# Order of weight loads, grouping of the layer-norm statistics and queue of the X loads in a macaron block

**Trace summary.** How to read it: one execution, slowest core, us unless ns; L and a number is a source line. 1 busy time by engine, 2 the same in 40 slices (tenths; PEclk the granted TensorE clock), 3 DMA queues, 4 the chain that set the end, 5 groups by cost and what they waited for, 6 DMA issues and landing times.

```text
span 4522.7 us, 54216 instructions; the slowest of 8 cores (4505.5 to 4522.7 us)
## 1 busy us (share of the span) xinstructions
PE 3596.9 (80%) x15712; PEld 1467.3 (32%) x15712; DVE 2163.5 (48%) x5160; ACT 907.3 (20%) x1481; POOL 399.8 (9%) x652
## 2 busy tenths in 40 slices
PE   1589899998989899545655542699989898999999
PEld 1234333333334333222222111233333343433333
DVE  4454453635354454534344454646353544545353
ACT  2021203031211203211112212030302112030302
POOL 1001010101010010010000001001010101101000
PEclk9889999999999999777777675899999999999999
DMA  4111111212021110010000002011120211111111
GB/s 141 38 33 52 33 52 33 59 31 80 19 66 45 40 47 1 24 47 29 28 24 1 1 18 75 10 33 57 33 79 18 69 43 43 52 33 52 38 33 75
DMA packets 142095, 190.33 MB, mean 42 GB/s; under 512 B 11624, under 2 KB 69096, under 8 KB 141808
## 3 DMA queue, kind: packets, MB, share of 16 engines
q1 hardware_dynamic: 98304, 102.79, 7.8%
q10 hardware_dynamic: 43504, 84.09, 6.1%
HBM read 178.44 MB, written 8.39 MB: 41 GB/s over the span
## 4 chain that ended last, share of the span: by engine, by line
PE 63%; DVE 22%; issue 7%; ACT 3%; DMA 3%; DVEq 1%; POOL 0%; ACTq 0%; POOLq 0%; SPq 0%
PE psp L122 40%; PE psb L122 21%; DVE SCR L383 10%; DVE SCR L379 1%; DVEq L79 1%; DMA STG<-fo 1%; DVE ARN L455 1%; DVE VH L386 1%; DVE SCR L198 1%; DVE SCR L196 1%; ACT ARN L227 1%; PE pbb L234 1%; DMA X<-x 1%; DVE SC L827 0%; DVE SC L830 0%
## 5 line engine op out<-in xcount | busy, mean ns | idle before, releaser
L122 PE MATMUL psp<-WB,ARN 128*128 128x512 bf16 x4096 | 952.6, 380 | 19.5 <-DVE ARN L455 19.5
L411 ACT ACTIVATE EXPT<-psp 128x512 bf16<-128x512 f32 x704 | 415.1, 597 | 2291.4 <-PE psp L122 2263.5
L473 DVE SCALAR_TENSOR_TENSOR X<-psp,X 128x512 f32<-128x512 f32 x512 | 353.8, 691 | 420.1 <-PE psp L122 420.0
L122 PEld LDWEIGHTS psp<-WB,ARN 128*128 128x128 bf16 x4096 | 371.7, 98 | 500.5 <-issue 99.9
L122 PE MATMUL psb<-WA,XN 128*128 128x512 bf16 x2048 | 484.2, 384 | 53.4 <-DVE SCR L383 53.3
L122 PE MATMUL psp<-WA,XN 128*128 128x512 bf16 x2048 | 484.3, 384 | 42.5 <-DVE SCR L383 42.0
L439 DVE TENSOR_TENSOR CTXH<-psb,SC 128x512 bf16<-128x512 f32 x64 | 44.3, 692 | 818.9 <-PE psp L122 603.9
L122 PE MATMUL psp<-QH,KH 128*128 128x512 bf16 x1024 | 407.8, 417 | 4.9 <-DVE X L473 4.9
L383 DVE SCALAR_TENSOR_TENSOR SCR<-psp,GTM,SCR 128x128 f32<-128x128 f32 x896 | 314.2, 351 | 106.1 <-DVE SCR L383 15.3
L383 DVE SCALAR_TENSOR_TENSOR SCR<-psb,GTM,SCR 128x128 f32<-128x128 f32 x896 | 314.2, 351 | 105.0 <-DVE SCR L383 19.7
L122 PE MATMUL psb<-EXPT,VH 128*128 128x512 bf16 x704 | 288.2, 409 | 89.6 <-DVE SCR L383 81.7
(11 more groups left out here) (109 smaller groups left out, 2451.0 us busy)
## 6 DMA issues: line engine op xcount, KB each, us to landing
STG<-fv SPq DMA_DIRECT2D x256, 256.0 KB, 2.8
STG<-fo ACTq DMA_DIRECT2D x256, 256.0 KB, 2.8
STG<-fq_t SPq DMA_DIRECT2D x32, 256.0 KB, 2.7
STG<-fk_t SPq DMA_DIRECT2D x32, 256.0 KB, 2.7
y<-X ACTq DMA_DIRECT2D x16, 512.0 KB, 5.0
X<-x SPq DMA_DIRECT2D x8, 512.0 KB, 16.2
X<-x ACTq DMA_DIRECT2D x8, 512.0 KB, 17.2
STG<-wo_t ACTq DMA_DIRECT2D x16, 256.0 KB, 2.8
```

Of the source, the lines that this page charges most:

```text
L122: eo.matmul(o, l, r, start=s, stop=p, skip_group_check=True),
L411: eo.activation(o, i_, AF.Exp, scale=SCALE_FFN),
L473: eo.scalar_tensor_tensor(o, a, 0.5, x, ALU.mult, ALU.add),
```

**Timings so far.**

| | value |
|---|---|
| time before, median of 2 runs | 4594.74 us (4570.53 and 4618.95) |
| profiled execution, its own time | 4525.41 us |
| its span on the slowest core | 4522.7 us (cores 4505.5 to 4522.7) |
| TensorE matmul busy | 3596.9 us, 80% |
| VectorE busy | 2163.5 us, 48% |
| ScalarE busy | 907.3 us, 20% |
| GpSimd busy | 399.8 us, 9% |
| chain that ended last | PE 63%, DVE 22%, issue 7%, ACT 3%, DMA 3% |

**Reference program.**

```python
x = x + 0.5 * ffn(layernorm(x))   # SwitchHead attention
x = x + attn(layernorm(x))        # gated linear attention (GLA)
x = x + 0.5 * ffn(layernorm(x))

# ffn: 8 heads, 8 experts for value and output, top 2 of 8 by sigmoid
gate_v = top2_gate(sigmoid(x @ sel_v.T)); gate_o = top2_gate(sigmoid(x @ sel_o.T))
q = x @ q_w.T; k = x @ k_w.T
v = sum over e of (x @ v_w[h, e]) * gate_v[h, e]
ctx = softmax(q @ k.T / sqrt(128)) @ v
out = sum over h, e of (ctx * gate_o[h, e]) @ o_w[h, e]

# attn: q = silu(x Wq.T), k = x Wk.T, v = x Wv.T, decays from cumlogsumexp(k),
# state S += k v, o = q S * scale; RMS norm of o, times gate * sigmoid(gate),
# gate = x Wg1.T Wg2.T; result o @ Wo.T
```

**Modification.** It does four things: the layer norm finishes the statistics of all 16 tiles in one group instead of two groups of 8; in the FFN the first head's `fq_t` and `fk_t` pieces come ahead of `fo`; in the GLA stage the first two heads' `wq_t`, `wk_t`, `wv_t` pieces come ahead of `wo_t`; and all 16 loads of X are issued by SyncE instead of alternately by SyncE and ScalarE.

```diff
 def emit_ln(kb, B):
     ...                       # bn_stats and bn_aggr of all 16 tiles, unchanged
-    for G in range(2):
-        i0 = 8 * G
-        mv = LNS[:, 2 * i0:2 * i0 + 16].rearrange("p (i k) -> p i k", k=2)
-        va = LNS[:, 32 + i0:40 + i0]
-        rall = [("LNS", i) for i in range(i0, i0 + 8)]
+    mv = LNS[:, 0:32].rearrange("p (i k) -> p i k", k=2)
+    va = LNS[:, 32:48]
+    rall = [("LNS", i) for i in range(NT)]
     # add eps (DVE), Ln and Exp (ACT), copy, multiply, negate (DVE):
     # before once for each 8 tiles, after once for all 16
...
-        for i in range(i0, i0 + 8):
+    for i in range(NT):
     # normalize (ACT), 8 transposes (PE), copy to XN (DVE), unchanged

 def emit_ffn(kb, B, din, ld):
     ld.run(pieces, q="sp", ceng="gp")          # fv of head 0
-    ld.run(w_contig_pieces(din["fo"], 0, 8192, B["WB"], 0, [("WB",)]), q="act", ceng="gp")
     ld.run(w_head_slice_pieces(din["fq_t"], B["QKW"], 0, 0, [("QKW",)])
            + w_head_slice_pieces(din["fk_t"], B["QKW"], 1024, 0, [("QKW",)]),
            q="sp", ceng="gp")
+    ld.run(w_contig_pieces(din["fo"], 0, 8192, B["WB"], 0, [("WB",)]), q="act", ceng="gp")

 def emit_gla(kb, B, din, ld):
-    ld.run(w_contig_pieces(din["wo_t"], 0, 8192, WB, 0, [("WB",)]), q="act", ceng="gp")
...
     ld.run(qkv_pieces(0), q="sp", ceng="gp")
     ld.run(qkv_pieces(1), q="sp", ceng="gp")
+    ld.run(w_contig_pieces(din["wo_t"], 0, 8192, WB, 0, [("WB",)]), q="act", ceng="gp")

 def build_program():
             for i in range(NT):
-                kb.op("sp" if i % 2 == 0 else "act",
-                      lambda eo, d=B["X"][:, i * D:(i + 1) * D],
+                kb.op("sp", lambda eo, d=B["X"][:, i * D:(i + 1) * D],
                       s=din["x"].ap()[:, i * D:(i + 1) * D]: eo.dma_start(d, s),
                       reads=[], writes=[("X", i)], tag="dx")
```

More of the change, by code:

```diff
@@ new lines, in emit_ln @@
+    mv = LNS[:, 0:32].rearrange("p (i k) -> p i k", k=2)
+    va = LNS[:, 32:48]
+    rall = [("LNS", i) for i in range(NT)]
+    kb.op("dve", lambda eo, o=va.rearrange("p (i k) -> p i k", k=1), a=mv[:, :, 1:2]:
+          eo.tensor_scalar(o, a, EPS_LN, None, ALU.add), reads=rall, writes=[("LNS", "t")])
+    kb.op("act", lambda eo, o=va, a=va: eo.activation(o, a, AF.Ln),
+          reads=[("LNS", "t")], writes=[("LNS", "t")])
+    kb.op("act", lambda eo, o=LNS[:, 48:64], a=va: eo.activation(o, a, AF.Exp, scale=-0.5),
+          reads=[("LNS", "t")], writes=[("LNS", "a")])
@@ new lines, in emit_ln, with evac @@
+    kb.op("dve", lambda eo, o=va.rearrange("p (i k) -> p i k", k=1), a=mv[:, :, 0:1]:
+          eo.tensor_copy(o, a), reads=rall, writes=[("LNS", "t")])
+    kb.op("dve", lambda eo, o=va, a=va, b=LNS[:, 48:64]: eo.tensor_tensor(o, a, b, ALU.mult),
+          reads=[("LNS", "t"), ("LNS", "a")], writes=[("LNS", "t")])
+    kb.op("dve", lambda eo, o=va, a=va: eo.tensor_scalar(o, a, -1.0, None, ALU.mult),
+          reads=[("LNS", "t")], writes=[("LNS", "t")])
+    for i in range(NT):
+        slot = i % 2
+        xst = ARN[:, slot * D:(slot + 1) * D]
+        rst = arnk(slot * D, (slot + 1) * D)
+        kb.op("act", lambda eo, o=xst, a=X[:, i * D:(i + 1) * D],
+              s=LNS[:, 48 + i:49 + i], b=LNS[:, 32 + i:33 + i]:
+              eo.activation(o, a, AF.Identity, bias=b, scale=s),
+              reads=[("X", i), ("LNS", "a"), ("LNS", "t")], writes=rst)
+        pb = PBB[i % 2]
+        rpb = ("PBB", i % 2)
+        for dc in range(ND):
+            kb.op("pe", lambda eo, o=pb[:, dc * 128:(dc + 1) * 128],
+                  a=xst[:, dc * 128:(dc + 1) * 128], idt=IDT[:, :]:
+                  eo.transpose(o, a, idt),
+                  reads=rst + [("IDT",)], writes=[rpb])
+        def evac(eo, pbx=pb, i=i):
+            src = pbx.ap().rearrange("p (c q) -> p c q", c=ND)
+            dstv = B["XN"].ap().rearrange("p (c t) -> p c t", c=ND)[:, :, i * 128:(i + 1) * 128]
+            return eo.tensor_copy(dstv, src)
+        kb.op("dve", evac, reads=[rpb], writes=[("XN", i)])
```

**Outcome.** The edit saved 1.7% of the run time.

The changed kernel took 4467.1 us (median of 11 runs) against 4570.18 us for the kernel before (10 runs). The ratio is 0.9833 with a 95% interval of 0.9789 to 0.9876. Timed again beside the kernel before it was 0.9876 (0.9856 to 0.9896). The ratios and spans given here leave out executions and cores of a die that showed a lower granted clock, while the medians in microseconds contain some of them. The first ratio is what comes out of the means when two executions of the kernel before at 4569.83 and 4570.53 us are counted; the changed kernel's mean of 4463.4 us, over the mean of the other four (4520.83 to 4526.45 us), gives 0.9866. So the change is worth about 1.2 to 1.4%, and 1.7% only with those two. The profiled executions took 4525.41 us before and 4464.13 us after, and their spans differ by 61.6 us (1.36%).

What follows compares the result with a forecast made beforehand. TensorE was taken to wait for ScalarE's queue and the weight stream, not arithmetic. Gains of 18.6, 18.6 and 16.4 us, summed as 54, less 5 for X, leave 49 us off 4594.74; predicted 4540 us, between 4480 and 4580.

Steps and rivals of the forecast that it cites:

- The trap that the prediction saw: First FFN: early Q groups run, but ScalarE must issue all of `fo` first; third gate's sigmoid at 120.3 instead of 138.85.
- FFN starts: First and third stage: `fq`/`fk` ahead of `fo`, with the joined layer norm, gain 18.6 us each.
- GLA start: GLA stage: `wo` issues from 1905.94 still hold ScalarE; first Silu at 1932 instead of 1948.34, a gain of 16.4 us.
- Layer norm: Layer norm before each stage: joining takes out the gap between tile 7's transposes and the activation, 2.4 us.
- X on one queue: X loads at the kernel's start: one queue removes nothing; 5 us charged for less overlap of issues.
- The strongest rival: X loads: single queue streams at half the rate, 25.5 us more, early Q groups buy nothing; 4620 us, chance 0.02 slower.

**Why the prediction was right in its mechanism, and which terms were off.**

**The main cause.** The gain is the new order of the weight loads at the three stage starts. With nothing but the two orders moved, the ratio was 0.9892 (0.9868 to 0.9916) and the three stage starts became 51.0 us shorter, of the 58.9 us that all terms of the change give in its traces (the span fell from 4522.7 to 4463.6 us, with 8.1 us of that from places where no code differs). Before, three waits stood in a row behind each layer norm: ScalarE's 16 issues of the large weight, then the small pieces behind them through the two staging slots, then TensorE's first projection. The change takes the small pieces out of that row and leaves the first wait: the stretch from the first `fo` issue to the third gate's sigmoid went from 44.6 to 28.1 us, with the issues themselves 27.85 us.

**The trap that the prediction saw.** It said that the early projections would not be gained in full, since ScalarE must issue all of `fo` before the third gate's sigmoid and TensorE stops after about two Q groups. That held: the first Q group came 40.9 us sooner, the sigmoid only 16.8 us, and TensorE stood idle for 20.34 us in between. The predicted time for the sigmoid was 120.3; it came at 122.02. Moving that large load to SyncE in the changed kernel brought it to 105.01, which shows that ScalarE's issues were the wait.

**FFN starts.** Predicted 18.6 us each with the layer norm's 2.4. Measured 16.6 from the order plus 2.8 and 3.1 from the layer norm, less 2.6 for X in the first stage: 16.8 in stage one, 19.6 in stage three.

**GLA start, the term that was mis-sized.** The prediction took the start of the `wo` issues as 1905.94 ("They begin at 1905.94"), and got 16.4 us with the layer norm. 1905.94 was a row of the chain, the transfer of a later piece, sent when the first cast (from 1905.25) had freed its slot, while ScalarE's issues had begun at 1902.31. That made the gain 3.6 us too small, and the issues then took 26.71 us instead of 28.4. Measured: 19.2 us from the order and 3.2 from the layer norm, 22.4 in all. With this order put back alone, the stretch from the `wo` issue to the first Silu was 45.56 us again instead of 26.79, and the span 19.5 us longer.

**Layer norm.** Joining the groups was said to save 2.4 us each, the gap between the two groups; the three became 2.8, 3.2 and 3.1 us shorter.

**X on one queue.** The charge of 5 us was about twice too high: the first statistics waited until 34.15 instead of 31.59, in four other traces with one queue until 33.06 to 33.75, in two others with two queues until 31.85 and 31.99. The rate hardly changed, 307 GB/s against 310 in 26 us windows of the two traces, though SyncE needed 15.01 us to issue all sixteen instead of 5.30 for its eight. (Neither the one queue nor the joined layer norm was tried alone; what each is worth is read from the traces.) The strongest rival, half the rate on one queue, did not happen. The Trainium skill, page "DMA: Bandwidth & Descriptors", section "Issuing engines are not separate DMA queues", says that queues of several engines run on the same 16 DMA engines and save only the time to issue; the two rates agree with it.

**The sum and the time.** The prediction's terms add up to 48.6 us, 1.1%; the spans show 61.6 us, 1.36%, and the timings 1.2 to 1.4% (1.7% if two executions of the kernel before at 4570 us are counted). Of the missing 13 us, 5.2 are the order's gain at the GLA start (19.2 against 14.0), 2.4 the charge for X, 1.9 the layer norms, 0.8 the FFN starts, and 2.7 are left: 1.8 us lost behind the first Silu, where two groups of projections ran at the low clock, and 4.5 us gained where no code differs, which is luck. Of these, 3.4 us are one piece of the same work late in the GLA stage, which took 13.11 instead of 16.51 us at a granted clock of 0.97 instead of 0.66; another piece took longer, 15.54 us instead of 13.11. The time itself, 4467.1 us, lies below the range of 4480 to 4580, though. That step failed in its base: 49 us were taken off the median 4594.74 (which gives 4546; 4540 was stated), and that median came from two runs, while the profiled execution of 4525 us lay beside it; sixteen later executions of the kernel before, all but two of those that the ratios count, took 4519 to 4526 us. Taken off those, the same 49 us give 4470 to 4477. "The width is mostly the spread of the kernel before" was right about the risk, and the range was laid on the wrong side of it.

**What was left on the table.** The load order and the issuing engine are two remedies for largely the same wait. The order alone gave 59.1 us of span, the engine alone (large loads on SyncE, old order) 99.1, the whole change with the large loads on SyncE about 115 (4407.7 against 4522.7), not 158. The engine gives more since it frees two things: the large load starts during the layer norm (64.20 instead of 94.22), and ScalarE's sigmoids and Silus no longer stand behind it.

**What to carry to other kernels.**

A DMA issue is an instruction in its engine's stream: it can't start before the work ahead of it is done, and if it must wait for a staging slot it holds everything behind it: here a sigmoid that came 0.2 us after the last of 27.85 us of issues, and at 105.01 instead of 122.02 once another engine issued them. So when a load is moved, ask what stays behind it in the same stream, and count the gain at the first instruction that needs both, not at the first one that runs early. Give long loads that are paced by staging slots to an engine that computes nothing (here worth 99.1 us of span with the order unchanged), and read the start of a stream's issues from that engine's own timeline, not from the transfers in the chain.

**What the runs showed that was not expected.**

Sixteen 256 KB pieces through two slots took 26.7 to 30.0 us wherever their destination was free, whichever engine issued them (26.71, 27.85 and 28.64 on ScalarE, 28.71 and 30.00 on SyncE): about 1.7 to 1.9 us a piece.

An early projection did not spare TensorE the low clock behind the wait. Windows of the changed kernel over two groups of the same projection in the GLA stage, before and behind the 15.79 us of idle at the first Silu (window, length, busy us of PE, PEld, DVE, ACT, POOL with counts, granted clock, DMA share, GB/s):

```profile
1893.60:1895.50 1.90, 1.89 (x9) 0.69 (x7) 0.69 (x1) 0.00 (x0) 0.36 (x1) 1.00 0.59 149
1911.28:1914.85 3.57, 3.57 (x8) 1.01 (x8) 0.00 (x0) 0.00 (x0) 0.61 (x1) 0.50 0.51 147
```

Before the wait the granted clock was 1.00 (2.4 GHz) and 8 matmuls took 1.89 us; behind it the clock was 0.50 (1.2 GHz) and they took 3.57 us, and so did the next group, at 1915.79. The same came in three more traces with this order, behind 16.23 to 18.50 us of idle: both groups took 3.50 to 3.57 us. In the kernel before, the second group behind the Silu took 1.89 us, since the wait of 32.50 us lay in front of the first projection and the slow groups began there. So 1.8 us of what the early projection had gained were lost again right behind the Silu (from its table load to the next Q group 11.45 us instead of 9.62).

One reading stays open: the first early Q group of the first FFN, at 92.75, took 3.57 us too, though the window over it (92.75 to 96.30) shows a granted clock of 1.00.
